# Rounding the first tile of each weight pair on ScalarE in a block-quantized feed-forward layer

### Which function is being tuned?

```python
def _quantize_elem(x, ebits, mfrac, max_norm):
    ax = jnp.abs(x)
    priv = jnp.floor(jnp.log2(jnp.where(ax == 0, 1.0, ax)))
    priv = jnp.maximum(priv, float(-2 ** (ebits - 1) + 2))
    scale = jnp.exp2(priv - mfrac)
    return jnp.clip(jnp.round(x / scale) * scale, -max_norm, max_norm)

def _quantize_mx(x, ebits, mfrac, emax_elem, max_norm):
    xb = x.reshape(shp[:-1] + (shp[-1] // 32, 32))
    amax = jnp.max(jnp.abs(xb), axis=-1, keepdims=True)
    scale = jnp.exp2(jnp.floor(jnp.log2(jnp.where(amax == 0, 1.0, amax))) - emax_elem)
    return (_quantize_elem(xb / scale, ebits, mfrac, max_norm) * scale).reshape(shp)

gate = einsum(q_act(x), q_w(w_gate));  up = einsum(q_act(x), q_w(w_up))
inter = jax.nn.silu(gate) * up
x = _layernorm(x + einsum(q_act(inter), q_w(w_down)))
```

### What does the change do?

For every pair from unit 3 on, VectorE rounds only the second tile's half of Y16. The first half is rounded by ScalarE in two passes with a bf16 result in between: it adds 2^16 to the integer code, which leaves multiples of 512 in bf16, and then subtracts it again into the 16-bit integer. ScalarE starts when the first tile's division is done, at a fixed place in its order: behind the absolute values of the next pair's second tile and ahead of the next SiLU or down copy and the next pair's sticky passes. The clip on VectorE now waits for ScalarE's second pass as well as for its own rounding.

```diff
+GRID_512 = 2.0 ** 16
...
+        w_up, w_down = sem("w_up"), sem("w_down")
...
+                def weight_grid(v):
+
+                    n = v - 2
+                    codes = Y16[:, 0:2048]
+                    h.wait_ge(w_y, 2 * v + 1)
+                    h.activation(codes.bitcast(BF16), codes.bitcast(U16), Act.Copy, bias=GRID_512).then_inc(w_up, 1)
+                    h.wait_ge(w_up, n)
+                    h.activation(codes.bitcast(U16), codes.bitcast(BF16), Act.Copy, bias=-GRID_512).then_inc(w_down, 1)
+
...
                     if v + 1 < NU:
                         weight_abs(v + 1, 1)
+                    if v < NU:
+                        weight_grid(v)
                     if gu_index(u) is not None:
                         silu(gu_index(u), 0)
...
                 def weight_round(v):
                     h.wait_ge(w_y, 2 * v + 2)
-                    h.tensor_scalar(Y16[:].bitcast(U16), Y16[:].bitcast(U16), ROUND_512, -ROUND_512,
-                                    Alu.add, Alu.add).then_inc(w_mag, 1)
+                    codes = Y16[:, 2048 if v >= 3 else 0:].bitcast(U16)
+                    h.tensor_scalar(codes, codes, ROUND_512, -ROUND_512, Alu.add, Alu.add).then_inc(w_mag, 1)
 
                 def weight_clip(v):
                     h.wait_ge(w_mag, v + 1)
+                    if v >= 3:
+                        h.wait_ge(w_down, v - 2)
                     h.tensor_scalar(Y16[:], Y16[:], W_MAX, -W_MAX, Alu.min, Alu.max).then_inc(w_clip, 1)
```

### Where does the old version spend its time?

One profiled execution on the slowest core, in us unless ns is written; L12 is line 12 of the kernel. 1 busy time (PEld: TensorE's weight loads), 2 busy tenths in 40 slices (PEclk: granted clock), 3 DMA queues, 4 the chain that ended last, 5 costly groups with the idle time before them and its releaser, 6 DMA issues.

```text
span 1824.6 us, 26785 instructions; the slowest of 8 cores (1797.7 to 1824.6 us)
## 1 busy us (share of the span) xinstructions
PE 1555.6 (85%) x9004; PEld 911.2 (50%) x9004; DVE 1610.7 (88%) x2009; ACT 1138.9 (62%) x988; POOL 48.6 (3%) x52
## 2 busy tenths in 40 slices
PE   3578669999989888897989888899988889788995
PEld 1343333444434333586634333688433435676884
DVE  2848897999999999967899999878999999998995
ACT  4714746766666666656766666666666666565764
POOL 0000000000000000011000000011000000110000
PEclk7789799999989999998999999999999999999998
DMA  8910252444433334589834333689543444699525
GB/s 284 305 66 26 79 128 93 138 141 144 154 117 125 127 118 138 148 156 189 201 139 135 120 117 137 168 194 208 156 128 117 138 139 145 174 238 233 183 93 185
DMA packets 61671, 274.76 MB, mean 151 GB/s; under 512 B 5984, under 2 KB 23136, under 8 KB 35424
## 3 DMA queue, kind: packets, MB, share of 16 engines
q1 hardware_dynamic: 54624, 247.88, 43.0%
q0 software_dynamic: 6912, 25.17, 9.0%
HBM read 231.08 MB, written 41.94 MB: 150 GB/s over the span
## 4 chain that ended last, share of the span: by engine, by line
PE 37%; DVE 22%; issue 21%; DMA 9%; ACT 8%; SPq 1%; DVEq 1%; ACTq 0%; POOLq 0%
PE bank L547 13%; PE bank L549 12%; PE bank L572 6%; DMA WST<-wdA 6%; ACT ABS L588 5%; DVE WQ L872 4%; DVE Y L864 3%; DVE Y L853 2%; DVE ABS L811 2%; DVE ABS L816 2%; DMA INTER<-xprev 1%; DMA WST<-wuA 1%; DVE INTER L946 1%; ACT IM L619 1%; DVE IQ L941 1%
## 5 line engine op out<-in xcount | busy, mean ns | idle before, releaser
L547 PE MATMUL bank<-XQ,WQ 128*128 128x512 bf16 x1984 | 764.5, 385 | 89.7 <-DVE WQ L872 89.4
L549 PE MATMUL bank<-XQ,WQ 128*128 128x512 bf16 x1984 | 764.4, 385 | 0.0
L591 ACT ACTIVATE WST<-WST 128x2048 bf16<-128x2048 uint16 x192 | 469.8, 2495 | 0.0
L853 DVE SCALAR_TENSOR_TENSOR Y<-WST,WINV 128x2048 f16<-128x2048 f32 x192 | 438.0, 2284 | 2.0 <-issue 0.4
L588 ACT ACTIVATE ABS<-WST 128x2048 bf16<-128x2048 bf16 x192 | 365.1, 1902 | 82.0 <-DMA WST<-wdA 57.6
L572 PE MATMUL bank<-WQ,IQ 128*128 128x256 bf16 x3072 | 360.2, 281 | 30.3 <-DVE WQ L872 28.9
L547 PEld LDWEIGHTS bank<-XQ,WQ 128*128 128x128 bf16 x1984 | 196.4, 99 | 345.8 <-issue 124.6
L572 PEld LDWEIGHTS bank<-WQ,IQ 128*128 128x128 bf16 x3072 | 307.9, 101 | 79.1 <-issue 35.2
L549 PEld LDWEIGHTS bank<-XQ,WQ 128*128 128x128 bf16 x1984 | 196.3, 99 | 234.9 <-issue 13.8
L599 ACT ACTIVATE INTER<-bank 128x512 f32<-128x512 f32 x128 | 76.3, 597 | 307.6 <-PE bank L549 295.1
L872 DVE TENSOR_TENSOR WQ<-Y,WEM 128x4096 bf16<-128x4096 f16 x96 | 220.0, 2292 | 22.5 <-DVE Y L864 22.0
(11 more groups left out here) (144 smaller groups left out, 1089.0 us busy)
## 6 DMA issues: line engine op xcount, KB each, us to landing
WST<-wgA SPq DMA_DIRECT2D x64, 1024.0 KB, 5.1
WST<-wuA SPq DMA_DIRECT2D x64, 1024.0 KB, 5.5
WST<-wdA SPq DMA_DIRECT2D x64, 1024.0 KB, 7.1
resd<-YB POOLq DMA_DIRECT2D x24, 512.0 KB, 11.0
resd<-IM POOLq DMA_DIRECT2D x24, 512.0 KB, 9.4
INTER<-xprev SPq DMA_DIRECT2D x16, 512.0 KB, 13.1
INTER<-xown SPq DMA_DIRECT2D x16, 512.0 KB, 14.9
resd<-IQ SPq DMA_DIRECT2D x32, 256.0 KB, 3.7
```

What stands on the lines that cost most here:

```text
L547: h.matmul(psG(n, hf)[:], wq[:, c * 128:(c + 1) * 128], xs, start=(c == 0), stop=(c == NC - 1))
L549: mm = h.matmul(psU(n, hf)[:], wq[:, 2048 + c * 128:2048 + (c + 1) * 128], xs, start=(c == 0), stop=(c == NC - 1))
L591: h.activation(lobf(wtile(v, i)), lo16(wtile(v, i)), Act.Copy, scale=STICKY).then_inc(w_stk, 1)
L853: h.scalar_tensor_tensor(Y16[:, i * 2048:(i + 1) * 2048].rearrange("p (c m) -> p c m", m=128), wtile(v, i).rearrange("p (c m) -> p c m", m ...
```

### What were the times without the change?

| | before |
|---|---|
| time, median of 3 (lowest, highest) | 1822.67 us (1820.54, 1931.43) |
| profiled execution: its time / its span | 1826.22 us / 1824.6 us |
| TensorE busy | 1555.6 us (85%) |
| VectorE busy | 1610.7 us (88%) |
| ScalarE busy | 1138.9 us (62%) |
| DMA, read and written | 150 GB/s over the span |
| mean granted TensorE clock | 0.944 of full |

### What was predicted before the run?

The prediction took VectorE to bound the 48 later gate-and-up units and ScalarE, waiting for weights, to hold up the down units. From 1822.7 us, minus 14 plus 7 gave about 1816 us, between 1792 and 1852.

### Did it help?

Faster: a run takes 1.6% less time than it did.

The changed kernel takes 1791.36 us (median; 1789.88 to 1797.05). The ratio to the kernel before is 0.9836 with a 95% interval of 0.9811 to 0.9862, which is about 30 us less. The profiled execution took 1792.32 us with a span of 1790.8 us on core 3, the slowest core; the mean of the eight spans went from 1812.7 to 1783.2 us, so the gain is one of all cores.

The account below looks back on a forecast made before the run.

Parts of the forecast that it names:

- VectorE paces the gate-and-up units: 48 gate-and-up units behind the first group: VectorE sets the pace, busy nearly all of 16.22 us between SiLU products.
- half of the rounding is 0.6 us: Gate-and-up pairs: rounding both tiles takes VectorE 1.22 us; moving half frees about 0.6 us, 29 us in 48 units.
- only about half of that time would be gained: 48 gate-and-up units: about half of the 0.6 us survives ScalarE's delays, 48 x 0.3 = 14 us gained.
- 3.8 to 5.0 us for the two passes: ScalarE, each pair: estimated cost of both passes, from rows of 1.90 us (absolute values) and 2.50 us (sticky pass).
- slack of 1.57 us behind the sticky passes: Gate-and-up unit, ScalarE: only 1.57 us spare before the second SiLU, with the first SiLU 0.5 to 1.5 us later.
- a loss of 7 us: Down units: VectorE is not the limit, so no gain; a loss of 0.3 us allowed in 24 units, 7 us.
- ScalarE's time at 14.7 to 15.9 us in a 15.5 us unit: Down units: ScalarE, about 10.9 us busy of 15.5 us, rises to 14.7 to 15.9 us with the two passes.

### Why was the prediction right in its direction and too small?

The measured cause: in the gate-and-up units VectorE sets the pace, the change takes 0.53 us of each from it, and ScalarE does the moved work in two passes of 1.91 us, in time in which it had waited. In the 48 gate-and-up units behind the first group (groups 1 to 3) VectorE stood idle for only 18.6 us of 783.8 before and 19.8 us of 762.3 after (means over the cores). When VectorE was given its rounding back while ScalarE still made both passes, the kernel took 1822.68 us, a ratio of 0.9990 (0.9963 to 1.0017) to before: the gain was gone entirely. The clock is not the main cause either: at the same granted TensorE clock, 0.98 of full, gate-and-up group 2 took 253.0 us on a core of the changed kernel and 257.7 us on one of the kernel before. With the change in the gate-and-up pairs alone the ratio was 0.9846, with it in the down pairs alone 0.9971.

The forecast was 1816 us, between 1792 and 1852, and a change within 2% with a chance of 0.79. The kernel took 1791.4 us (ratio 0.9836): within 2%, at the very edge of the range, with two of its four executions above 1792 us and two below. The direction was right, and the gain was some 30 us where 7 us was forecast. Step by step:

- That VectorE paces the gate-and-up units was right. VectorE is busy 98% of gate-and-up group 2 before and after, and when 7.6 us of its work there went, the group became 7 us shorter.
- That half of the rounding is 0.6 us was a little high. The half-width instruction takes 685 ns where the full one took 1,218 ns, so half the columns cost 56% of the time; the place it holds in VectorE's order shrank from 1.13 us (start to next start, 704.91 to 706.04 us on core 0 before) to 0.61 us.
- That only about half of that time would be gained, since ScalarE's passes would delay the SiLU, was the largest error in the gate-and-up units. It gave 14 us for the 48 units of groups 1 to 3; they gave 21.5 us, 0.45 us each. I had allowed 3.8 to 5.0 us for the two passes, since the sticky pass, which also reads uint16, takes 2.50 us. They took 1.91 us each, the price of the absolute values, so the low end held. By the Trainium skill, "ScalarE: Activation LUTs", section "What ACT_TABLE_LOAD costs", an ACTIVATE with immediate scale and bias takes 186 ns and 0.833 ns an element, an estimate of 1.89 us for 2,048 elements; the trace agrees for the passes (1.91 us) and not for the sticky pass (2.50 us). With 1.91 us each, the passes end 2.3 us before the clip needs them in the unit read, and the second SiLU, whose slack of 1.57 us behind the sticky passes I thought too small, ends at 1014.01 us, before VectorE begins the products at 1014.29. Over the whole kernel VectorE waited 12.1 us for SiLUs, against 9.4 us before. With the first tile left unrounded, without the passes, the 48 units took 757.1 us against 762.3 us with them and 783.8 us before, so the passes gave back 5 of 26.7 us, not half.
- The first group of gate-and-up units I left at nothing, and it gave 3.2 us (211.8 to 208.6).
- The down units I charged with a loss of 7 us. They did not lose: with the change in the down pairs alone the kernel took 0.9971 (0.9942 to 1.0000) of the time before. ScalarE indeed became nearly full there, 111.9 of 124 us busy in one group against 85.6 of 123, but its added work displaced waits: over the kernel those ahead of the absolute values, mostly for weights, fell from 82.0 to 39.5 us, and those ahead of the copies of the down results, for TensorE, from 55.4 to 1.5 us. In the changed kernel a down unit with ScalarE nearly without a gap looks like this:

```profile
816.50 1.93 ACT L591 ACTIVATE ABS<-WST 128x2048 bf16<-128x2048 bf16 x1
818.30 1.93 ACT L601 ACTIVATE Y<-Y 128x2048 bf16<-128x2048 uint16 x1
820.32 1.91 ACT L603 ACTIVATE Y<-Y 128x2048 uint16<-128x2048 bf16 x1
822.14 0.58 ACT L641 ACTIVATE YB<-bank 128x512 f32<-128x512 f32 x1
822.62 2.51 ACT L594 ACTIVATE WST<-WST 128x2048 bf16<-128x2048 uint16 x1
824.99 0.58 ACT L641 ACTIVATE YB<-bank 128x512 f32<-128x512 f32 x1
825.45 2.50 ACT L594 ACTIVATE WST<-WST 128x2048 bf16<-128x2048 uint16 x1
828.16 0.60 ACT L641 ACTIVATE IM<-bank 128x512 f32<-128x512 f32 x1 [0.22 <-DMA resd<-IM]
828.66 1.90 ACT L591 ACTIVATE ABS<-WST 128x2048 bf16<-128x2048 bf16 x1
830.46 0.59 ACT L641 ACTIVATE IM<-bank 128x512 f32<-128x512 f32 x1
831.47 1.91 ACT L591 ACTIVATE ABS<-WST 128x2048 bf16<-128x2048 bf16 x1 [0.42 <-DMA WST<-wdA]
```

  The unit is 14.97 us long (816.50 to 831.47), with 0.64 us of named waits on ScalarE. I had put ScalarE's time at 14.7 to 15.9 us in a 15.5 us unit: at 1.91 us a pass it fits, and at 2.50 us, an estimate from these rows, it would have come to some 15.5 us (14.33 us and twice 0.59), which no run tried.

The misses add up: 7.5 us in groups 1 to 3, 3.2 us in group 0 and, from the stage times, 13.7 us in the down units (7 us of loss charged, 6.7 us of gain seen) make 24.4 us, and 1816 less 1791.4 is 24.6 us. That they meet so closely is partly luck, for the terms are means over the cores of one execution and the time is that of the slowest core. The last of these terms is the weakest. In one execution the first down group took from 121.9 to 136.1 us on the eight cores of the kernel before and from 120.4 to 128.4 us on those of the changed one, so single stage times there say little; what the down pairs are worth, between nothing and about 11 us, stays open. So does its cause: the third down group took 145.0 us before, 140.9 after and 141.1 with VectorE's rounding put back, so there the few us are not shown to come from VectorE's time.

### What carries over to other kernels?

Where one engine is busy nearly all the time in a stage, a fraction of a microsecond taken from it per unit can come back for the most part (0.45 of 0.53 us a unit here), even if it costs another engine seven times as much (3.82 us for 0.53 us), as long as that work starts early enough, ends before its reader and fits the waits of that engine. Price the moved instruction from a row with the same access pattern, and not only the same type: here the two rows at hand, 1.90 and 2.50 us, lay 1.2 us a pair apart, and a full down unit had 0.64 us of waits left. To tell a saved instruction from a shifted schedule, do the work on both engines: with the rounding done by both, the kernel took 1822.68 us, the time of before.

### What did the runs show of the hardware?

ScalarE passes over as many elements had two prices. Reading contiguous uint16 (the first pass, 1,906 ns) and reading every second bf16 (the absolute values, 1,904 ns) took the same time, and so did the second pass, from bf16 to contiguous uint16 (1,910 ns); the sticky pass, which reads every second uint16, scales it and writes every second bf16 in the same place, took 2,485 ns. The strided write, the strided read of uint16, the strided access in place and the scale in place of an added constant set it apart; no run separated them.

With the passes in the kernel the gap between clip and multiply on VectorE was 0.59 us instead of 0.24 us in 5 of the 96 units, three gate-and-up and two down. They were the same five units on all eight cores, and again the same five when both engines rounded; before the change and with the passes left out, no unit had the long gap on any core. So it goes with a place in the program. The first row below is the usual gap, the second the long one, from VectorE's timeline after:

```profile
996.33 2.29 DVE L888 TENSOR_TENSOR WQ<-Y,WEM 128x4096 bf16<-128x4096 f16 x1 [0.24 <-DVE Y L880]
...
1028.18 2.29 DVE L888 TENSOR_TENSOR WQ<-Y,WEM 128x4096 bf16<-128x4096 f16 x1 [0.59 <-DVE Y L880]
```

What causes it was not tried. The three gate-and-up units make 1.05 us (3 times 0.35 us) of the 5 us that the passes cost in groups 1 to 3.
